# One dbu product in eight moved from VectorE to GpSimd in a selective scan

## The diff under test

In the last state of every group of four, the dbu product of the second half is left out of VectorE's work and made by GpSimd, right behind its products of the group's second state. GpSimd reads B from b_rows, four rows of a chunk that one DMA broadcasts from DRAM over the partitions; for this the store to DRAM takes B's rows beside C's. VectorE's scan of that half waits for GpSimd's signal. Room comes from two shared buffers: the feed-forward block's `part` is written over `whole`, so that ebuf has half its size, and the convolution's weights lie in hs until the scan begins.

```diff
--- before.py
+++ after.py
@@ -169,7 +169,6 @@
         wk_sb = sb("wk_sb", [P, D])
         wv_sb = sb("wv_sb", [P, D])
         normw_sb = sb("normw_sb", [P, 1])
-        convw_sb = sb("convw_sb", [P, E * KCONV])
         wconv = sb("wconv", [P, KCONV, E])
         bdt_sb = sb("bdt_sb", [P, EH])
         dpar_sb = sb("dpar_sb", [P, EH])
@@ -210,12 +209,13 @@
         delta = sb("delta", [P, BATCH, EH, SEQ])
         du = sb("du", [P, BATCH, EH, SEQ])
         xdb = sb("xdb", [RANK + 2 * NST, SEQ])
-        ebuf = sb("ebuf", [P, EH, SEQ])
+        ebuf = sb("ebuf", [P, SEQ])
         sbuf_ = sb("sbuf_", [P, EH, SEQ])
         s2buf = sb("s2buf", [P, EH, SEQ])
         c_all = sb("c_all", [P, NST, CH])
         dbu = sb("dbu", [P, SLOTS, CH])
         hs = sb("hs", [P, SLOTS, CH])
+        b_rows = sb("b_rows", [P, NST // NPT, CH])
         prod = sb("prod", [P, SLOTS, CH])
         state = sb("state", [P, STEPS])
         y2 = sb("y2", [P, EH, CH])
@@ -226,15 +226,18 @@
         rinv = sb("rinv", [P, 2])
 
 
+        convw_sb = hs[:, 0:E * KCONV // CH, :].rearrange("p s t -> p (s t)")
+
         def as_slots(t):
             return t.rearrange("p h (s t) -> p (h s) t", t=CH)
 
-        part, turn, whole = as_slots(ebuf[:, :, :]), as_slots(sbuf_[:, :, :]), as_slots(s2buf[:, :, :])
+        turn, whole = as_slots(sbuf_[:, :, :]), as_slots(s2buf[:, :, :])
+        part = whole
 
         jbuf, sn, act_sb = as_slots(zs[:, 0, :, :]), as_slots(delta[:, 0, :, :]), as_slots(u[:, 0, :, :])
         pm = jbuf[:, :, :].rearrange("p (a s) t -> p a (s t)", a=2)
         pT = sn[:, :, :].rearrange("p (a s) (i d) -> p a (s i) d", a=2, d=P)
-        vt = ebuf[:, 0, :].rearrange("p (i d) -> p i d", d=D)
+        vt = ebuf[:, :].rearrange("p (i d) -> p i d", d=D)
 
         def qT(b):
             return du[:, b, 0, :]
@@ -242,7 +245,7 @@
         def kT(b):
             return du[:, b, 1, :]
 
-        c_dram = nc.dram_tensor("c_scratch", [BATCH, NST, SEQ], F32, kind="Internal").ap()
+        bc_dram = nc.dram_tensor("bc_scratch", [BATCH, 2 * NST, SEQ], F32, kind="Internal").ap()
         ps = ctx.enter_context(nc.psum_tensor("ps", [P, 8, CH], F32))
 
 
@@ -284,6 +287,8 @@
         dA_ready = sem("dA_ready")
         B_ready = sem("B_ready")
         dbu_ready = sem("dbu_ready")
+        b_loaded = sem("b_loaded")
+        pool_dbu_ready = sem("pool_dbu_ready")
         h_ready = sem("h_ready")
         prod_ready = sem("prod_ready")
         y_added = sem("y_added")
@@ -373,7 +378,7 @@
             sp.dma_start(half_of(0, 0), x_dram[0][:, 0:HT, :]).then_inc(x_loaded[0], 16)
             sp.dma_start(normw_sb[:, :], norm_w.rearrange("(p o) -> p o", o=1)).then_inc(win_loaded, 16)
             sp.dma_start(win_sb[:, :], w_in).then_inc(win_loaded, 16)
-            sp.dma_start(convw_sb[:, :], conv_w.rearrange("e o k -> (e o k)").partition_broadcast(P)).then_inc(conv_w_loaded, 16)
+            sp.dma_start(convw_sb, conv_w.rearrange("e o k -> (e o k)").partition_broadcast(P)).then_inc(conv_w_loaded, 16)
             sp.dma_start(wx_sb[:, :, :], w_x.rearrange("(p c) r -> p c r", c=EH)).then_inc(mamba_w_loaded, 16)
             sp.dma_start(wdt_sb[:, :], w_dt).then_inc(mamba_w_loaded, 16)
             sp.dma_start(a_sb[:, :, :], a_log.rearrange("(p c) n -> p c n", c=EH)).then_inc(small_w_loaded, 16)
@@ -395,12 +400,17 @@
 
                 b, c = q // NCH, q % NCH
                 sp.wait_ge(side_copied, DONE["xdb", q])
-                sp.dma_start(c_dram[b, :, c * CH:(c + 1) * CH], xdb[RANK + NST:RANK + 2 * NST, cols(q)]).then_inc(c_stored, 16)
+                sp.dma_start(bc_dram[b, :, c * CH:(c + 1) * CH], xdb[RANK:RANK + 2 * NST, cols(q)]).then_inc(c_stored, 16)
                 sp.wait_ge(c_stored, 16 * (q + 1))
                 for g in range(NST // 2):
+                    if g == (NST // 2 - 1 if q else 1):
+                        if q:
+                            sp.wait_ge(pool_dbu_ready, NST // NPT * q)
+                        src = bc_dram[b, NPT - 1:NST:NPT, c * CH:(c + 1) * CH].partition_broadcast(P)
+                        sp.dma_start(b_rows[:, :, :], src).then_inc(b_loaded, 16)
                     if q:
                         sp.wait_ge(prod_ready, STEPS * (q - 1) + 4 * (g + 1))
-                    src = c_dram[b, 2 * g:2 * g + 2, c * CH:(c + 1) * CH].partition_broadcast(P)
+                    src = bc_dram[b, NST + 2 * g:NST + 2 * g + 2, c * CH:(c + 1) * CH].partition_broadcast(P)
                     sp.dma_start(c_all[:, 2 * g:2 * g + 2, :], src).then_inc(c_loaded, 16)
                     sp.wait_ge(c_loaded, 16 * (q * NST // 2 + g + 1))
             finals = [g for g in GROUPS if g[0] == "norm4"]
@@ -475,6 +485,12 @@
                         pool.nop(nofuse=True)
                     sl = (2 * r + h) % SLOTS
                     g.tensor_tensor(prod[:, sl, :], hs[:, sl, :], c_row, ALU.mult).then_inc(prod_ready, 1)
+                if r == 1:
+                    b, c = q // NCH, q % NCH
+                    pool.wait_ge(b_loaded, 16 * (q + 1))
+                    pool.wait_ge(du_ready, q + 1)
+                    g.tensor_tensor(dbu[:, SLOTS - 1, :], b_rows[:, i, :], du[:, b, 1, c * CH:(c + 1) * CH], ALU.mult)\
+                        .then_inc(pool_dbu_ready, 1)
 
             def key_tile(J, col, first):
 
@@ -911,8 +927,10 @@
                         dve.wait_ge(B_ready, i * NPT + (q * NST + r + 1))
                     if not (q == 0 and is0(i) and r < 2):
                         dve.wait_ge(h_ready, i * (2 * NPT) + (q * STEPS + 2 * r + h + 1 - SLOTS))
+                    if (r, h) == (NPT - 1, 1):
+                        continue
                     v_.tensor_tensor(dbu[:, (2 * r + h) % SLOTS, :], ps[:, BB, :], du[:, b, h, c * CH:(c + 1) * CH], ALU.mult)\
-                        .then_inc(dbu_ready, 1)
+                        .then_inc(dbu_ready, EH if r == NPT - 1 else 1)
 
             def scan(q, i, r):
 
@@ -920,7 +938,10 @@
                 k = i * (2 * NPT) + (q * STEPS + 2 * r)
                 for h in range(EH):
                     sl = (2 * r + h) % SLOTS
-                    dve.wait_ge(dbu_ready, k + (h + 1))
+                    if (r, h) == (NPT - 1, 1):
+                        dve.wait_ge(pool_dbu_ready, NST // NPT * q + i + 1)
+                    else:
+                        dve.wait_ge(dbu_ready, k + (h + 1))
                     dve.wait_ge(dA_ready, k + (h + 1))
                     if not (q == 0 and is0(i) and r < 2):
                         dve.wait_ge(prod_ready, k + (h + 1 - SLOTS))
```

## The computation

```python
def step(h, inp):
    d_t, B_t, C_t, u_t = inp
    dA = jnp.exp(d_t[..., None] * A)
    h = dA * h + (d_t * u_t)[..., None] * B_t[:, None, :]
    y = jnp.einsum('ben,bn->be', h, C_t)
    return (h, y)
...
x = x + mamba(layernorm(x), ...)
x = x + ffn(layernorm(x), ...)       # imag = w_imag * sin(theta + hidden * 0.1)
x = x + attention(layernorm(x), ...)
x = x + ffn(layernorm(x), ...)
```

## Baseline

| what | before |
|---|---|
| median of 3 runs (lowest to highest) | 487.37 us (486.23 to 492.34) |
| the profiled execution: time, span | 489.46 us, 487.7 us |
| VectorE (DVE) busy | 384.4 us, 79% |
| TensorE (PE) busy | 385.0 us, 79% |
| ScalarE (ACT) busy | 255.1 us, 52% |
| GpSimd (POOL) busy | 241.2 us, 49% |
| load of C rows into c_all, 512 KB, issue to landing (median of 32) | 3.6 us |

### One profiled run, no edit

One profiled execution on the slowest core, in us unless ns is written; L12 is line 12 of the kernel. 1 busy time (PEld: TensorE's weight loads), 2 busy tenths in 40 slices (PEclk: granted clock), 3 DMA queues, 4 the chain that ended last, 5 costly groups with the idle time before them and its releaser, 6 DMA issues. The chain is left out here.

```text
span 487.7 us, 4867 instructions
## 1 busy us (share of the span) xinstructions
PE 385.0 (79%) x1408; PEld 218.2 (45%) x1408; DVE 384.4 (79%) x665; ACT 255.1 (52%) x440; POOL 241.2 (49%) x252
## 2 busy tenths in 40 slices
PE   1959875987998675947898777987868886799785
PEld 1323321533443234634444344544446665387654
DVE  5989969978499886454799999999947985255466
ACT  2354486442566674523655553555337784433563
POOL 3827655654467793140667665766754624100340
PEclk9979997898999998786999999999989998999979
DMA  7144204220014220000121211000000000000001
GB/s 190 54 130 135 82 15 159 88 86 1 0 35 140 86 84 7 0 1 0 45 81 49 87 49 37 1 1 0 3 0 0 23 0 22 1 0 2 1 0 44
DMA packets 15739, 21.22 MB, mean 44 GB/s; under 512 B 2016, under 2 KB 6944, under 8 KB 15712
## 3 DMA queue, kind: packets, MB, share of 16 engines
q1 hardware_dynamic: 15712, 20.90, 13.2%
HBM read 19.72 MB, written 1.18 MB: 43 GB/s over the span
## 5 line engine op out<-in xcount | busy, mean ns | idle before, releaser
L477 POOL TENSOR_TENSOR prod<-hs,c_all 128x512 f32<-128x512 f32 x128 | 163.8, 1301 | 102.5 <-DVE hs L928 56.0
L1258 PE MATMUL ps<-prod,ident 128*128 128x512 f32 x256 | 128.9, 625 | 10.2 <-DVE y L947 6.1
L634 ACT ACTIVATE ps<-delta,a_sb 128x512 f32<-128x512 f32 x128 | 88.1, 692 | 85.9 <-DVE hs L928 84.7
L914 DVE TENSOR_TENSOR dbu<-ps,du 128x512 f32<-128x512 f32 x128 | 81.6, 679 | 15.4 <-PE ps L1252 15.2
L928 DVE TENSOR_TENSOR_SCAN hs<-ps,state,dbu 128x512 f32<-128x512 f32 x64 | 78.2, 1265 | 6.0 <-issue 6.0
L928 DVE TENSOR_TENSOR_SCAN hs<-ps,dbu 128x512 f32<-128x512 f32 x64 | 74.5, 1204 | 8.1 <-issue 8.1
L1258 PEld LDWEIGHTS ps<-prod,ident 128*128 128x128 f32 x256 | 49.7, 198 | 57.7 <-issue 35.8
L431 POOL TENSOR_TENSOR rstd<-var_eps,minus_half 128x4 f32<-128x4 f32 (+1 forms) x15 | 16.3, 1089 | 98.5 <-DVE var_eps L802 93.2
L1252 PE MATMUL ps<-b,bsel 96*128 96x512 bf16 x64 | 25.8, 403 | 41.4 <-DVE dbu L914 39.6
L1319 PEld LDWEIGHTS ps<-w_sb,u 128*128 128x128 f32 x256 | 36.0, 209 | 20.5 <-DVE u L978 12.4
L1311 PE MATMUL ps<-xnT,w_sb 128*128 128x512 f32 x64 | 38.6, 699 | 7.9 <-DVE y L947 3.3
(11 more groups left out here) (123 smaller groups left out, 512.1 us busy)
## 6 DMA issues: line engine op xcount, KB each, us to landing
c_all<-c_scratch SPq DMA_DIRECT2D x32, 512.0 KB, 3.6
out_dram<-x_tok SPq DMA_DIRECT2D x4, 256.0 KB, 2.3
x_tok<-ttn_a_hidden_states_dram SPq DMA_DIRECT2D x2, 256.0 KB, 2.9
convw_sb<-in_L_attn_a_conv_w_dram SPq DMA_DIRECT2D x1, 512.0 KB, 4.7
x_tok<-ttn_a_hidden_states_dram SPq DMA_DIRECT2D x1, 512.0 KB, 4.7
w_sb<-in_L_ffn_W_dram SPq DMA_DIRECT2D x2, 256.0 KB, 3.7
win_sb<-in_L_attn_a_W_in_dram SPq DMA_DIRECT2D x1, 256.0 KB, 3.7
wout_sb<-in_L_attn_a_W_out_dram SPq DMA_DIRECT2D x1, 128.0 KB, 2.9
```

What stands on the lines that cost most here:

```text
L477: g.tensor_tensor(prod[:, sl, :], hs[:, sl, :], c_row, ALU.mult).then_inc(prod_ready, 1)
L634: s.activation(ps[:, DA + h, :], delta[:, b, h, c * CH:(c + 1) * CH], ACT.Exp, scale=a_sb[:, h, bass.ds(i * NPT + r, 1)]).then_inc(dA_read ...
L914: v_.tensor_tensor(dbu[:, (2 * r + h) % SLOTS, :], ps[:, BB, :], du[:, b, h, c * CH:(c + 1) * CH], ALU.mult)\
L1258: mm(ps[:, YY + h, :], ident[:, :], prod[:, (2 * r + h) % SLOTS, :], start=is0(i) and r == 0, stop=True, skip_group_check=True).then_inc(y ...
```

## Timing with the edit

Faster: a run takes 0.77% less time than it did.

The changed kernel takes 483.24 us (median of 16 runs, 481.76 to 484.75) against 487.51 us (485.85 to 492.34) for the kernel before in the same comparison. The ratio is 0.9923, with a 95% interval from 0.9905 to 0.9941: it is faster, by 4.3 us as the medians have it (3.8 us as the ratio has it, 2.9 to 4.6), and within 2%. The forecast was 479.5 us, so about half of the 8.1 us expected did not come. A median here is over all runs of a kernel and a ratio only over those within 1.5% of its fastest, so in the first four experiments, where the two tell different stories, both are given.

A forecast was written before the change was run, and what follows sets the result against it. VectorE was taken to set the pace in the second pair of chunks, not always in the first. Savings of 5.4 and 2.7 us gave 487.4 - 8.1 = 479.3 us; predicted 479.5, between 475.5 and 486.5 (8 in 10).

The forecast's parts named there:

- 8.1 us expected: Whole scan: saving of 5.4 us in the second pair of chunks plus 2.7 us in the first.
- the 1 MB loads: B rows, one load per chunk, twice a C load: issued several states ahead, so counted as nothing.
- GpSimd has room: Four states of the scan: GpSimd works 9 x 1.27 = 11.4 us while VectorE works about 14.
- nearly all of their 5.4 us: Second pair of chunks: VectorE sets the pace, so nearly all of 5.4 us should come off.
- 2.7 us for such waits: First pair of chunks: half of 5.4 us counted, as VectorE's saving partly becomes a wait for TensorE.
- VectorE's busy share of 24.5 to 24.8 us in 25: Second pair of chunks: VectorE busy 24.48 and 24.83 us of 25, so taken to set the pace.
- A product was counted at its duration, 0.68 us: Each of 16 dbu products taken off VectorE in the scan was to save up to 0.68 us.
- 10.9: All four chunks: the most that can come off VectorE, 16 x 0.68 = 10.9 us.
- The way to slower that was named: GpSimd falls behind its 3 us slack, VectorE waits 1.4 us in 16 groups: 498 us; over 2% slower, chance 0.06.

The follow-up runs named there:

- the first four experiments: Changed kernel without new products 480.68 us, with VectorE keeping all its products 489.28, with three products later 484.58; kernel before with shared buffers alone 490.46.

## Review

### Why the prediction was wrong by half

**What held.** Direction, and that the time lies between 475.5 and 486.5 us; the range was wide, and the largest cost below was no term of it. The kernel before took 487.51 us and the changed one 483.24 us, ratio 0.9923 (0.9905 to 0.9941). The new GpSimd product takes 1.27 us as forecast, and never comes late for its scan. In the scan the 1 MB loads and the shared buffers cost nothing that a trace shows: with the shared buffers alone no state took more than 0.01 us longer, apart from stretches that the clock or the feed-forward block decides, and without the new products, but with the loads, the two places where VectorE stood still (below) are gone.

**The step that failed: "GpSimd has room", which put the cost of its 16 new products for VectorE at nothing, so that the last two of the scan's four chunks (16 states each) would give nearly all of their 5.4 us.** They give 2.5 us: chunk 2 gives 2.3 us and chunk 3 0.2 us (chunks are counted from 0). The forecast asked whether GpSimd would be late, and not what its longer unbroken work does to VectorE. The main cause of the shortfall is that VectorE stands still while GpSimd multiplies: 2.5 us, of the 3.6 us by which the 4.55 us won in the trace fall short of the 8.1 us forecast. The rest is a price per product that was 1.5 us too high in all, less small differences the other way.

*VectorE stands still while GpSimd multiplies.* Some VectorE instructions whose inputs lie in SBUF (on-chip memory) are held up by GpSimd's products. In chunk 3 the addition of the Mamba block's output to x_tok, the layer's input, takes 2.40 us instead of 0.86, because the new product changes when GpSimd's next ones run; the scaling of x_tok in chunk 0 takes 3.94 us instead of 2.97, because it waits for the new product too. Together 2.5 us. That the product is the cause is shown by leaving it out and keeping the loads and the shared buffers: both are back at their old times (0.86 and 2.97 us). That it is the place and not the amount of GpSimd's work is shown by moving things. With the new products made beside all of VectorE's own and never read, the addition came 0.57 us later and took 0.85 us; with the product one state later the addition took 0.87 us, but an instruction on four elements, 0.17 us before, took 0.95; with that addition two states earlier and one product later the kernel took 480.01 us, against 483.95 us for the changed kernel on the same chip (2.1 us of that in the states that the moves concern; the rest is not explained). VectorE's dbu (the product of B with delta times u), which reads PSUM and SBUF, is not touched: 657 to 693 ns over all 112, beside GpSimd's products. Nor is everything on SBUF alone: in the changed kernel 16 of the 64 batch-norm statistics begin under a product and take 268 to 279 ns, the others 269 to 295. The page "GPSIMD Engine Reference" of the Trainium skill, section "Key points", says that GpSimd shares its SBUF interfaces with VectorE, and names VectorE instructions with two SBUF inputs and those in a two-port mode as the ones that contend. The trace agrees as far as it goes: the addition has two SBUF inputs, and the statistics, which are not held up, have one. The scaling and the instruction on four elements have one tensor input, from SBUF, and write to SBUF; whether those two run in such a mode, no run here shows.

*Savings that another engine swallows.* Four of the 16 products bought nothing, 2.4 us in all: what VectorE saves comes back one to three states later as a wait. In chunk 3 it waits 0.59 us for TensorE, which has 16 matmuls of the output projection ahead of the broadcast of B; in chunk 0 for ScalarE, whose two table loads and two long activations stand ahead of the dA that the scan needs. With exactly those four products back on VectorE the kernel took 483.04 us, the changed kernel on the same chip 483.95 us, and each saved state together with the wait behind it took the same time to 0.02 us. The forecast had allowed 2.7 us for such waits, all in the first two chunks, by halving their 5.4 us; that the total nearly fits is luck. The first two chunks lose 1.8 us this way (and give 2.1 us in all, as 1.0 us more goes to the standing still in chunk 0), and the last two lose 0.6 us, where the forecast had ruled waits out from VectorE's busy share of 24.5 to 24.8 us in 25. A high share over 25 us does not mean that VectorE is the limit at each state.

**An error of size.** A product was counted at its duration, 0.68 us; taking one away moves the next instruction by 0.57 to 0.60 us, because one starts before the last has ended in the record. So the most to be had was 9.4 us, not 10.9.

**The sum again.** 9.4 us saved and 0.2 us at a state that is shorter with the shared buffers alone too, less 2.4 us swallowed, less 0.1 us at a state of chunk 1 whose cause stays open, less 2.5 us of standing still: 4.6 us, with 4.3 us measured by the medians and 3.8 us by the ratio. The way to slower that was named, GpSimd late for the scan, did not occur; the cost ran by another road.

### What to carry to other kernels

Before moving work to GpSimd, look in the trace for VectorE instructions on SBUF whose longest duration is far above their shortest, and at what GpSimd does when they come. When GpSimd's products fall beside such an instruction is worth as much as GpSimd's free time: moving one such instruction and one product by a state or two gave back 2.1 us by the trace, half of what the offload itself had won. Price a saving state by state and follow it to the next point where the engine meets the others. A saving just ahead of a wait on a fixed chain was worth nothing here. Where no such wait follows, the same offload was worth its whole size: of eight more products moved in the last two chunks, six gave 0.54 to 0.60 us each, and the kernel came to 477.04 us. Take the distance of instruction starts for the price of one, not its duration.

### What was not expected of the hardware

GpSimd and some of VectorE's instructions hold each other up one instruction at a time. In the kernel before, the addition to x_tok took 0.86 us and the GpSimd product beside it 1.72 us instead of 1.27; in the changed kernel the addition waited for two products (2.40 us). Even an instruction on four elements for each partition, 0.17 us, can wait for most of a product (0.95 us). A stopped instruction counts as busy, so neither busy share nor idle time shows the loss; only the longest duration in a group does (684 to 860 ns for that addition before, 685 to 2399 ns after).

Who comes next when one of them waits stays open. The addition that started 0.96 us after GpSimd's product came in behind that product (0.86 us), and so did one that started 0.34 us after it (1.47 us, with eight more products on GpSimd, which multiplied without a gap). One that started 0.65 or 0.66 us after it had to let the next product go first (2.40 us), the same in three traces. In all of them the input of GpSimd's next product was ready before its running one had ended.

The clock that TensorE is granted in the same stretch differs between executions of the same work: the matmuls that open chunk 2 ran at 0.50 in one trace (1.2 GHz; state 0: 7.17 us) and at 1.00 in another without a change there (2.4 GHz; 4.44 us). A single pair of profiles would have credited the change with 7.7 us.
